# First-layer matmuls of narrow expert items over 256 columns instead of 128, in a graph network with two expert layers

**Profile.** One profiled execution on the slowest core, in us unless ns is written; L12 is line 12 of the kernel. 1 busy time (PEld: TensorE's weight loads), 2 busy tenths in 40 slices (PEclk: granted clock), 3 DMA queues, 4 the chain that ended last, 5 costly groups with the idle time before them and its releaser, 6 DMA issues.

```text
span 1077.4 us, 16826 instructions
## 1 busy us (share of the span) xinstructions
PE 904.2 (84%) x5505; PEld 787.3 (73%) x5506; DVE 715.2 (66%) x1344; ACT 447.7 (42%) x776; POOL 320.9 (30%) x155
## 2 busy tenths in 40 slices
PE   3997999999688998868788345999999999999970
PEld 2876978888467885658577214998999998999970
DVE  7887867756678676976765761574585675545582
ACT  3222836543223331123121311465575675555660
POOL 4233001000001544101110064354354454344454
PEclk9998999999789997979899655799799999999995
DMA  7222000000685231102110055485476675656544
GB/s 239 78 78 79 0 1 33 7 1 1 237 327 166 93 103 59 40 1 98 40 60 1 1 151 199 169 279 183 177 266 220 236 271 208 215 194 214 185 185 143
DMA packets 47434, 141.01 MB, mean 131 GB/s; under 512 B 6553, under 2 KB 6934, under 8 KB 47134
## 3 DMA queue, kind: packets, MB, share of 16 engines
q1 hardware_dynamic: 37138, 125.16, 33.1%
q10 hardware_dynamic: 5772, 10.12, 2.7%
q0 software_dynamic: 4480, 5.14, 1.8%
HBM read 118.65 MB, written 21.75 MB: 130 GB/s over the span
## 4 chain that ended last, share of the span: by engine, by line
PE 63%; DVE 14%; issue 10%; POOL 7%; DMA 2%; ACT 1%; DVEq 1%; ACTq 0%; POOLq 0%; SPq 0%
PE bank L723 52%; PE bank L821 7%; POOL BIG L407 2%; DVE stats L1046 2%; POOL wsp L407 2%; POOL xg_rows L423 1%; DVE BIG L1039 1%; DVE X L1601 1%; POOL BIG L439 1%; DMA BIG<-og_rows,slot 1%; POOL HB L415 1%; DVE HB L1492 1%; PE bank L887 1%; DMA X<-in_x 1%; DVE XT L1039 1%
## 5 line engine op out<-in xcount | busy, mean ns | idle before, releaser
L723 PE MATMUL bank<-BIG 128*128 128x512 f32 (+5 forms) x1443 | 249.4, 333 | 3.5 <-DVE HB L1557 3.5
L723 PEld LDWEIGHTS bank<-BIG 128*128 128x128 f32 (+2 forms) x1443 | 220.3, 194 | 27.9 <-DVE HB L1557 3.7
L403 POOL TENSOR_TENSOR wsp<-raw,wsp 128x1024 fp32r<-128x1024 f32 x36 | 89.8, 2510 | 446.0 <-ACT wsp L454 446.0
L723 PE MATMUL bank<-wsp,BIG 128*125 128x512 f32 (+1 forms) x612 | 156.4, 406 | 4.5 <-DVE BIG L1039 3.4
L723 PEld LDWEIGHTS bank<-BIG,wsp 128*128 128x128 f32 x1080 | 140.6, 206 | 9.2 <-issue 5.7
L723 PE MATMUL bank<-BIG,wsp 128*128 128x256 f32 (+1 forms) x1080 | 140.9, 293 | 6.3 <-issue 5.3
L723 PEld LDWEIGHTS bank<-wsp,BIG 128*125 128x125 f32 (+1 forms) x612 | 115.4, 193 | 33.2 <-issue 5.3
L454 ACT ACTIVATE wsp<-raw 128x1024 fp32r<-128x1024 f32 x112 | 115.1, 1056 | 41.1 <-PE bank L723 38.9
L723 PE MATMUL bank<-wsp,XT 128*125 128x512 f32 x480 | 120.2, 411 | 13.7 <-issue 11.9
L407 POOL TENSOR_TENSOR wsp<-raw,wsp 128x1024 fp32r<-128x1024 f32 x36 | 86.3, 2397 | 124.7 <-ACT wsp L454 124.7
L723 PEld LDWEIGHTS bank<-wsp,XT 128*125 128x125 f32 x480 | 92.5, 195 | 37.8 <-issue 13.0
(11 more groups left out here) (225 smaller groups left out, 1036.1 us busy)
## 6 DMA issues: line engine op xcount, KB each, us to landing
raw<-in_wmoe SPq DMA_DIRECT2D x38, 1024.0 KB, 4.9
HB<-in_wmoe SPq DMA_DIRECT2D x19, 1024.0 KB, 4.8
U<-in_wmoe SPq DMA_DIRECT2D x19, 1024.0 KB, 4.8
raw<-in_wstat SPq DMA_DIRECT2D x36, 512.0 KB, 3.5
xg_rows<-BIG SPq DMA_DIRECT2D x1, 6656.0 KB, 22.9
og_rows<-BIG SPq DMA_DIRECT2D x1, 6144.0 KB, 39.0
Z<-xg_rows SPq DMA_DIRECT2D x10, 512.0 KB, 5.5
BIG<-gate_rows ACTq DMA_DIRECT2D x32, 156.5 KB, 3.1
```

What stands on the lines that cost most here:

```text
L403: pool.tensor_tensor(low, raw[:, slot, :], hi.bitcast(F32), ALU.subtract).then_inc(weight_lo, 1)
L723: last = pe.matmul(o_, l, r, start=start and n == 0 and m == 0, stop=stop and n == len(terms) - 1 and m == 2)
```

**Old kernel.**

| | before |
|---|---|
| median of 3 runs | 1080.97 us (1079.44 to 1085.67) |
| profiled execution | 1079.26 us |
| its span | 1077.4 us |
| mean granted TensorE clock | 0.902 |
| PE busy | 904.2 us (84%) |
| VectorE busy | 715.2 us (66%) |
| ScalarE busy | 447.7 us (42%) |
| GpSimd busy | 320.9 us (30%) |

**Computes.**

```python
x = x + gnn0(layernorm(x)); x = x + moe0(layernorm(x)); x = x + gnn1(layernorm(x))   # 625 nodes, width 512
# the last stage, where the change acts: 8 experts, the best 2 of each row, hidden width 2048
h = (x - mu) * rsqrt(var + 1e-5) * ln_g + ln_b
topk_vals, topk_idx = top_k(h @ w_r.T + b_r, 2)
gates = softmax(topk_vals)
hid = gelu(h @ W1[e] + b1[e])            # 512 -> 2048, for the two experts e of a row
expert = hid @ W2[e] + b2[e]             # 2048 -> 512
out = x + sum over the two experts of gates * expert
```

**Patch.** In a narrow item the 192 matmuls of the first layer take all 256 columns of XC and write all 256 columns of the result, as in a wide item. The second layer still runs over one tile of 128 rows. Nothing else differs.

```diff
             def item(i, tiles):
 
                 pe.wait_ge(xc_lo, i * 2 + 2)
-                nt = 128 * tiles
                 for m, (kind, q) in enumerate(ORDER):
...
                     if kind == "h":
                         for f in range(2):
-                            last = three(halves(2 + q % 4)[:, f, 0:nt],
+                            last = three(halves(2 + q % 4)[:, f, :],
                                          [(wh[:, kc, 128 * f:128 * f + 128], wl[:, kc, 128 * f:128 * f + 128],
-                                           XC[:, 0, kc, 0:nt], XC[:, 1, kc, 0:nt]) for kc in range(KD)],
+                                           XC[:, 0, kc, :], XC[:, 1, kc, :]) for kc in range(KD)],
                                          True, True)
```

**After the run.** New time over old: 0.9871, so faster.

| | before | after |
|---|---|---|
| median of 4 runs | 1082.82 us (1079.44 to 1085.67) | 1068.45 us (1067.45 to 1070.54) |
| profiled execution | 1079.26 us | 1067.45 us |
| its span | 1077.4 us | 1065.6 us |
| mean granted TensorE clock | 0.902 | 0.916 |
| PE busy | 904.2 us | 893.8 us |

The ratio is 0.9871, with a 95% interval of 0.9835 to 0.9907; the medians lie 14.4 us apart. More columns go through TensorE, and it is busy 10.4 us less, so many of its matmuls took less time each.

What follows compares the result with a forecast made beforehand. TensorE was taken to bound all nine items; 6.4 us added and 14.5 to 17.5 us removed, less something for VectorE, gave 9 us less, 1072 us, range 1066 to 1083.

Steps and rivals of the forecast that it cites:

- more columns at the item's start raise the clock: Last stage's narrow first and third items: 256 columns shorten low clock from 27 and 14 us to about 6 and 0-6.
- The reading of the chain of waits: All nine items: TensorE bounds the kernel, busy without a break, with the chain of waits running through it.
- The price: Four narrow items, eight first-layer units each: 0.20 us more per unit, 6.4 us added, all on the path.
- The first item's return: First item: about 6 us at the low clock instead of 27, giving back 10.5 us.
- The third item's return: Third item: none to 6 us at the low clock instead of 14, giving back 4 to 7 us.
- The allowance for VectorE: First item sped up: VectorE may not keep up, so something unspecified was taken off, leaving 9 us less forecast.
- the low stretches of before: First and third items before the change: 27 us and 14 us at the low clock, half their length lost.
- its sign: Whole kernel: faster; chance 0.73 of faster by over 0.5%, 0.10 within 0.5%, 0.17 slower by over 0.5%.
- The way to the other side: Clock follows idle time before; both low stretches stay, 6.4 us paid, 1087 us; slower by over 0.5%: chance 0.17.

**Why the prediction was right, and which step it lacked.**

The main cause of the measured gain is TensorE's granted clock in the first item of the last stage: 10.0 of the 12.3 us that the items gave in the first comparison, and all of what they gave in the second. Before, that item began at clock 0.50 (1.2 GHz) with 72 matmuls of 128 columns (three first-layer units, each one block of weights with 24 matmuls) and stayed there for 27.2 us in one trace and 18.1 in another, although TensorE was busy all the time. With 256 columns the clock was at 1.00 (2.4 GHz) after 3.3 and 5.7 us, and the item took 36.3 and 37.4 us instead of 46.3 and 42.0. The extra columns are those of blank slots; what they give is not used.

- **That more columns at the item's start raise the clock was right, and it is shown.** With 256 columns in the first three units alone the item took 36.6 us and the kernel 1065.6 us against 1072.2; with 256 columns in the last five alone the item took 43.6 us and the kernel 1076.1. Twelve unrelated matmuls of 512 columns, put straight before 128-column units, raised the clock after 6.2 us as well, and the 128-column units behind them kept it. By the Trainium skill, page TensorE: Matmul & The Clock Gate, section What's actually happening, "the default state is throttled, and activity releases the throttle". The traces agree for the wide matmuls, behind which the clock rose after 3.3 to 6.2 us; with 128-column matmuls TensorE was busy for 15.00 of 15 us and the clock stood at 0.50. The same page, section HAM oscillation — how this bites in real kernels, advises padding as one remedy where thin matmuls lose the clock in waits for transfers; here the padding helped in an item in which TensorE never waited.
- **The reading of the chain of waits was wrong for two items.** The prediction said that it runs through TensorE in all nine. In the first two it passes over GpSimd and time without a wait that shows, until 754.95 us before and 744.84 us after. That TensorE bounds the first item all the same is shown by the item's time: with 23.9 us less at the low clock it took 10.0 us less.
- **The price was a little too high.** The prediction added 6.4 us, from 0.20 us for each of 32 units. The fifth and ninth item, at full clock before and after, paid 1.38 and 1.39 us, so 5.5 us for four.
- **The first item's return was near.** 6 us at the low clock were expected and 3.3 measured. Half of the 23.9 us that went is 12.0 us, where the prediction had 10.5; less the item's own 1.4 us that makes 10.6 us, and 10.0 were seen.
- **The third item's return was within what was said.** 4 to 7 us were expected back; no fall was seen with 256 columns, all of its 13.7 us at the low clock went, and the item took 5.1 us less, its 1.4 paid. That the columns prevent the fall isn't shown, for in two other traces a third item with 128 columns didn't fall either.
- **The allowance for VectorE wasn't needed.** None of TensorE's idle time in the first item waited for it, and the sum came to 12.3 us where 9 were forecast.
- **The step that was missing: the low stretches of before were read from one execution as if they were fixed.** They aren't. In another execution of the same kernel (1071.4 us) the first item was low for 18.1 us and the third, behind the same sort of idle gap (0.84 us against 0.99), didn't fall at all and took 33.5 us instead of 39.9. In a second comparison, where most executions of before were of that shorter sort, the full change took 1070.96 us against 1072.08, ratio 0.9982 (0.9953 to 1.001), and the spans of the two traces differ by 0.4 us: 4.7 us back in the first item, 4.3 us paid in the three others. All four timed runs of before in the first comparison were 1079.4 us or more; of 60 in all, 21 were at 1077.9 us or more. So the forecast and its sign hold by the first comparison alone, and most of that comparison's gain goes with executions of before that are in the minority. Why all four were of that sort isn't known, and nothing in the prediction counted on it: to that extent the size of the gain, and that it is clear of the noise, is luck.
- **The way to the other side,** that the clock goes by the idle time alone and only the cost is paid, fell: the idle time before the first item was 5.35 us before and 5.17 after, and the clock rose after 27.2 and 3.3 us. In ten first items in all, the five that began with 128 columns were low for 17.0 to 27.2 us and the five that began with 256 or 512 for 3.3 to 6.2.

What stays open: whether the third item's fall is what makes each long execution of before long, and whether the wide columns are what prevents it. One trace with a fall (1079.3 us) and one without (1071.4 us) differ by it, by the first item and by the start of the last stage (661.8 and 664.4 us) together. Two kernels built to tell these apart, with one more branch that chose the columns by the item's number, lost the idle gap that precedes the fall. Of 18 executions of kernels with 256 columns in the first units of every narrow item (1062.7 to 1072.2 us), none lay over 5 us above the lowest of its own kernel, which fits but doesn't settle it. Nor did any of the five with 128 columns in the first three units and 256 in the last five (1075.4 to 1076.7 us), though the third item of the profiled one began with 128 columns behind 0.76 us of idle time.

**What to carry to other kernels.**

Where a stage begins at the low clock, try to give TensorE its widest matmuls first: here three units padded from 128 to 256 columns brought the first item's return, 36.6 us against 42.0 to 46.3, and the other five, which only cost 0.19 us each, can stay narrow. A narrow matmul that takes nearly as long as a wide one (2.79 against 2.99 us for 24) makes such padding nearly free. Before a clock effect is priced from one trace, look at a second trace of the same kernel: between the two traces of the kernel before, the first and the third item differ by 4.2 and 6.5 us.

**What was not expected of the hardware.**

- TensorE busy without a break on 128-column matmuls stayed at 1.2 GHz for 15.6 us in all four traces where an item began that way at the low clock; the rise came 2.7 to 11.8 us after the first second-layer unit, of 512-column matmuls, had begun.
- The same 128-column matmuls at 2.4 GHz didn't lower the clock when nothing interrupted them (33.4 us a whole narrow item). Behind 0.99 us of idle time the clock fell about 2.3 us into such an item in one trace; behind 0.84 and 0.76 us it held in two others.
- One more branch, with one more copy of the item's code, brought 12.6 to 12.8 us of idle time on TensorE before the first item (5.3 us without it) and behind the third and fifth (none without it), and made the kernel 2.5 to 3.4% slower.
